# Moments and normalisation of half the tokens, one tile at a time over 90 units, and the last chunks' powers overlapped

### Which function is being tuned?

```python
def _layernorm(x, axis=-1, eps=1e-05):
    m = jnp.mean(x, axis=axis, keepdims=True)
    v = jnp.var(x, axis=axis, keepdims=True)
    return (x - m) / jnp.sqrt(v + eps)

def _L0_attn_ref(x, W_qkv, b_qkv, W_out, b_out):   # 16 heads of 8, scores with a bias by distance
    ...
    probs = jax.nn.softmax(scores + bias[None], axis=-1)
    ...
    return out @ W_out.T + b_out

def _L0_ffn_ref(x, centroids, expert_biases, Ws_up, Ws_down, W_up, W_down):
    ...
    shared = jax.nn.silu(xf @ Ws_up) @ Ws_down
    aff = xf @ centroids.T
    _, idx = jax.lax.top_k(aff + expert_biases, 8)
    ...
    h = jax.nn.silu(jnp.einsum('td,edf->etf', xf, W_up))      # 64 experts, 64 hidden numbers each
    y = jnp.einsum('etf,efd->etd', h, W_down)
    routed = jnp.einsum('etd,te->td', y, cw)
    return (shared + routed).reshape(B, S, D)

x = _layernorm(x + _L0_attn_ref(x, ...), axis=-1)
x = _layernorm(x + _L0_ffn_ref(x, ...), axis=-1)
```

### Which lines change?

For the first half the four tiles of a chunk are no longer taken together. `bn_stats` goes by one tile in every second unit (q from 6 to 36), `bn_aggr` by two tiles in every second unit (q from 38 to 52), the variance at q = 54, the Newton step at q = 62, eight units behind the request for the power, and the normalisation by one tile on each of ScalarE and VectorE in every third unit (q from 66 to 87). For the second half, the transposes of its first chunk are issued ahead of the last matmuls down; the Newton step of chunks 4 and 5 stands behind the moments of chunk 6, and their normalisation on VectorE stands between the request for the last power and its Newton step.

```diff
@@ TensorE
+                if v == UNITS + DOWN_LAG - 1:
+
+                    finish(1, 0)
                 if v >= DOWN_LAG:
                     down(v - DOWN_LAG)
-            for q in range(4):
+            for q in range(1, 4):
                 finish(1, q)
@@ ScalarE
-                if 14 <= q < 18:
-                    if q == 14:
+                if 66 <= q < 90 and q % 3 == 0:
+                    if q == 66:
                         act.wait_ge(rstd_done, 5)
-                    norm(q - 14)
+                    i = (q - 66) // 3
+                    t = 4 * (i // 2) + i % 2
+                    last = nc.scalar.activation(x1[:, t, :], x1[:, t, :], ACT.Identity,
+                                                bias=shift[:, t:t + 1], scale=rstd[:, t:t + 1])
+                    if i % 2:
+                        last.then_inc(normed_a, 1)
@@ VectorE
                 if 2 <= q < 6:
                     take_sum(q - 2)
-                elif 6 <= q < 10:
-                    link(statistics(q - 6))
-                    link(aggregate(q - 6))
-                elif q == 12:
-                    inverse_std(4, slice(0, 16))
-                elif 14 <= q < 18:
-                    normalise_tiles(range(4 * q - 54, 4 * q - 52))
+                elif 6 <= q < 38 and q % 2 == 0:
+                    t = (q - 6) // 2
+                    link(nc.vector.bn_stats(stats[:, t, :], x1[:, t, :]), False)
+                elif 38 <= q < 54 and q % 2 == 0:
+                    dve.wait_ge(dve_chain, steps[0])
+                    for t in range(q - 38, q - 36):
+                        link(nc.vector.bn_aggr(mean_var[:, t, :], stats[:, t, :]), False)
+                elif q == 54:
+                    dve.wait_ge(dve_chain, steps[0])
+                    variance(slice(0, 16))
+                elif q == 62:
+                    newton_step(4, slice(0, 16))
+                elif 66 <= q < 90 and q % 3 == 0:
+                    i = (q - 66) // 3
+                    t = 4 * (i // 2) + 2 + i % 2
+                    last = nc.vector.tensor_scalar(x1[:, t, :], x1[:, t, :], mean_var[:, t, 0:1], rstd[:, t:t + 1],
+                                                   ALU.subtract, ALU.mult)
+                    if i % 2:
+                        last.then_inc(normed_d, 1)
...
                 link(statistics(c))
                 link(aggregate(c))
                 if c % 2:
-                    inverse_std(5 + (c - 5) // 2, slice(4 * c - 4, 4 * c + 4))
-            for c in range(4, 8):
+                    variance(slice(4 * c - 4, 4 * c + 4))
+                if c == 6:
+                    newton_step(5, slice(16, 24))
+            for c in range(4, 6):
+                normalise_tiles(range(4 * c + 2, 4 * c + 4))
+            newton_step(6, slice(24, 32))
+            for c in range(6, 8):
                 normalise_tiles(range(4 * c + 2, 4 * c + 4))
```

### What did one profiled run look like?

The page is one execution under the profiler, slowest core; times in us unless marked ns, Lnnn a source line. Parts: engine busy times, 40 slices in busy tenths (PEclk is TensorE's granted clock), DMA queues, the critical chain, the costliest instruction groups (busy, mean ns, idle before and its releaser), DMA issues. The chain is left out here.

```text
span 1157.8 us, 22928 instructions
## 1 busy us (share of the span) xinstructions
PE 1073.0 (93%) x7560; PEld 570.5 (49%) x7560; DVE 1037.4 (90%) x2015; ACT 932.7 (81%) x1780; POOL 307.4 (27%) x453
## 2 busy tenths in 40 slices
PE   6669999999999999999999997699999998999993
PEld 3223333333333333333333333478888875788882
DVE  3679999999999999999999995889999988999996
ACT  6448888888888888888888886488888877888883
POOL 3513444644344444434433342200000001000001
PEclk9769999999999999999999999699999999999997
DMA  5762445343444334343432101356666644666661
GB/s 173 226 163 75 132 133 147 111 120 102 118 110 115 110 103 109 106 120 112 117 103 78 35 19 45 116 206 230 237 243 240 232 146 181 228 232 238 243 215 37
DMA packets 89123, 167.99 MB, mean 145 GB/s; under 512 B 21029, under 2 KB 52773, under 8 KB 80293
## 3 DMA queue, kind: packets, MB, share of 16 engines
q1 hardware_dynamic: 88072, 165.72, 45.2%
q10 hardware_dynamic: 932, 0.80, 0.2%
HBM read 138.95 MB, written 26.74 MB: 143 GB/s over the span
## 5 line engine op out<-in xcount | busy, mean ns | idle before, releaser
L1185 DVE CUSTOM_DVE_ANT_0 junk<-ring_a,corr_add_sb 128x1024 bf16<-128x1024 f32 x512 | 601.8, 1218 | 40.3 <-PE ring_a L723 29.4
L1053 ACT ACTIVATE probs<-banks 128x512 f32<-128x512 f32 x1024 | 537.3, 604 | 95.7 <-PE banks L753 84.9
L753 PE MATMUL banks<-stack 60*128 60x128 bf16 (+3 forms) x1792 | 315.8, 290 | 9.0 <-DMA stack<-max_rows 6.3
L1494 POOL TENSOR_TENSOR probs<-probs,corr_mul_sb 128x256 f32<-128x256 f32 x256 | 186.8, 730 | 390.9 <-ACT probs L1053 390.4
L769 PE MATMUL banks<-probs,v_stage 128*32 128x512 f32 x2048 | 273.6, 606 | 2.5
L753 PEld LDWEIGHTS banks<-stack 60*128 60x128 bf16 x1792 | 128.7, 94 | 286.7 <-ACT probs L1053 253.8
L710 PE MATMUL ring_a<-stack 58*128 58x512 bf16 x512 | 200.6, 393 | 13.7 <-DVE row_max L1185 12.2
L913 PE MATMUL banks<-x_hi,w_two 128*128 128x512 f32 x528 | 210.2, 399 | 0.0
L723 PE MATMUL ring_a<-stack 58*128 58x128 bf16 (+2 forms) x1280 | 202.4, 256 | 0.0
L1365 DVE TENSOR_TENSOR hid_w<-cb,hid 128x512 f32<-128x512 f32 x256 | 177.3, 693 | 26.5 <-ACT hid L1108 1.2
L1108 ACT ACTIVATE hid<-banks 128x512 f32<-128x512 f32 x264 | 158.3, 600 | 50.0 <-PE banks L913 49.9
(11 more groups left out here) (100 smaller groups left out, 635.9 us busy)
## 6 DMA issues: line engine op xcount, KB each, us to landing
cb<-cw_dram SPq DMA_DIRECT2D x64, 1024.0 KB, 5.0
part_raw<-w_dram SPq DMA_DIRECT2D x66, 256.0 KB, 5.0
stack<-k_dram SPq DMA_DIRECT2D x94, 96.0 KB
stack<-k_dram SPq DMA_DIRECT2D x31, 288.0 KB
w_dram<-part_raw SPq DMA_DIRECT2D x33, 256.0 KB, 3.6
u_dram<-part_raw SPq DMA_DIRECT2D x32, 256.0 KB, 3.0
stack<-q_dram SPq DMA_DIRECT2D x30, 192.0 KB
stack<-q_dram SPq DMA_DIRECT2D x90, 64.0 KB
```

The source lines that it names most:

```text
L753: last = nc.tensor.matmul(banks[:, entry % 3, 128 * lo:128 * lo + width], stack[64 * kh:64 * kh + ROWS_B, n % 3, kc:kc + 128], stack[64 * ...
L1053: nc.scalar.activation(probs[:, s % NP_SLOTS, i, :], banks[:, b_entry["st", s, i] % 3, :], ACT.Exp).then_inc(st_free, 1)
L1185: nc.vector.tensor_tensor_reduce(out=junk[:, entry % 2, :], in0=ring_a[:, entry % 2, :], in1=corr_add[:, h, 896 - 128 * qt:896 - 128 * qt ...
L1494: nc.gpsimd.tensor_tensor(blk, blk, mul, ALU.mult).then_inc(diag_done, 1)
```

### How fast was the old version?

| what | before |
|---|---|
| time, median of three runs | 1161.62 us (1159.55 to 1161.69) |
| time of the profiled execution | 1159.66 us |
| its span in the profile | 1157.8 us |
| mean granted TensorE clock, as a share of full speed | 0.962 |
| busy: PE, VectorE, ScalarE, GpSimd | 93%, 90%, 81%, 27% of the span |
| `low` operations started in 14 us, from 1009 to 1121 us | 10 in each stretch |
| the same, in the three stretches from 939 to 981 us | 7, 5, 9 |
| chain that ended last, first piece of the tail | last matmuls down at 1135.87 us |

### What did the forecast say?

The prediction took TensorE to set the pace in quiet stretches and VectorE at the start of the half. From 1161.6 us, gains of about 9 and 3.2 us gave 1149.4 us; forecast 1149.5 us, between 1147 and 1153.5 us.

### Did it help?

The kernel now needs 1.2% less time.

| what | before | changed |
|---|---|---|
| time, median of four runs each, same chip | 1160.59 us (1159.36 to 1161.69) | 1147.78 us (1144.47 to 1148.94) |
| ratio of the times, 95% interval | | 0.9882 [0.9863, 0.9901] |
| time of the profiled execution | 1159.66 us | 1144.47 us |
| its span | 1157.83 us | 1142.67 us |
| start of the half (copy of unit q = 0) | 938.48 us | 936.02 us |

The change is 1.2% faster; 0.9882 of 1160.59 us is 1146.9 us. The last-but-one set of matmuls down starts in the kernel before at 1135.87 us, the time that the table of its profile gives for the first piece of the tail. Of the 15.2 us between the two spans, 2.46 us arose ahead of the half, where the two programs do the same; the change itself gave 8.51 us in the half and 4.19 us at the end, 12.7 us in all.

What follows compares the result with a forecast made beforehand.

Steps and rivals of the forecast that it cites:

- The term for the end: End of the program: shorter first wait, normalisation of chunks 4 and 5 and earlier transposes together gain about 3.2 us.
- the reasoning behind the half: Second half: some 8.5 us of VectorE's work spread over about 85 units with 0.10 us free each; gain about 9 us.
- 10.3 us of loss: Units 0 to 20 of the half: loss from moments, power wait with Newton step, normalisation and recovery, out of 13.2 us.
- crowded units: In the half after the change: the Newton step and a few overfull units should still cost about 1.5 us.
- TensorE alone as the one that sets the pace: Quiet stretch of the second half: TensorE busy all 14 us, ten units of 1.40 us; VectorE busy 12.98 us.
- The wait for the power: Start of the half: VectorE's wait of 3.01 us, part of the 10.3 us lost, is removed by the change.
- the earlier transposes: End of the program: issuing transposes earlier brings about 0.8 us.
- the first power: End of the program: the first wait for a power, 1.75 us, goes.
- ScalarE's four tiles: End: half of 2.14 us of normalisation moves into the second wait, but these tiles end last, keeping half that gain.
- The starting point: Whole kernel before the change: 1161.6 us, from which the gain of 12.2 us was subtracted.
- The way to the other side: Whole kernel: insertions stall both engines by their full length and TensorE's clock falls, giving about 1165 us; slower 0.04.

### Why was the prediction off, and where it held?

1149.5 us was forecast, 1147 to 1153.5 us. The median, 1147.78 us, lies in that range, and the ratio times the median of before on the same chip, 1146.9 us, a tenth of a microsecond under it. 12.1 us of gain were forecast; the medians differ by 12.8 us.

Two steps failed. The term for the end was too small: it put nothing down for the stores, and releasing them in two pairs took 1.11 us off. And the reasoning behind the half, a balance of VectorE's extra work against its free time summed over 85 units, was wrong, although its number came near: pieces of 1.31 us cost 1.12 us each even with eleven quiet units between them.

**The main cause.** A unit of the second half takes 1.40 us on TensorE, which is busy all the time, and as much on VectorE: from `weigh` to the point where a piece of extra work can start pass 1.21 us, and then the next `weigh` waits about 0.19 us, until the `low` in front of it is done. What decides is how long a single piece holds VectorE between two units. A piece that fits into these 0.19 us costs nothing; a longer one costs its length less 0.19 us, and since no stretch of units in these runs went faster than about 1.40 us a unit, the later units do not give it back. Five pieces show it, with lengths from the start of the piece to the next `weigh`:

| piece | length, us | the unit's excess over 1.40, us |
|---|---|---|
| statistics of one tile (changed kernel) | 0.20 | 0.02, given back by the next unit |
| normalisation of one tile (changed kernel) | 0.26 | 0.07 |
| Newton step, power ready (changed kernel) | 0.83 | 0.64 |
| moments of one chunk of four tiles (before) | 1.31 | 1.12 |
| variance, wait for the power and Newton step (before) | 4.02 | 3.83 |

The kernel before paid 4 x 1.13 us for the moments, 3.83 us for the wait with the Newton step, and about 1.9 us in the units of normalisation and recovery, 10.2 us in all. The changed one pays 0.64 us for the Newton step, about 0.5 us for eight single tiles of normalisation and 0.33 us for one gap on VectorE. The difference, 8.7 us, is within 0.2 us of the measured 8.51 us of the half; the cause of that gap is not known. The two large items were tried by themselves: with the moments of each chunk put back into one piece the half became 4.34 us longer, and with the wait put back 4.72 us longer.

**The half: forecast about 9 us, measured 8.5.** That 10.3 us of loss sat in the first twenty units and could go was right (10.2 went). About 1.5 us were expected to come back in crowded units, and the pieces that did come to 1.5 us; but 0.33 us of them are the gap, which nobody had in mind, so that this agreement is partly luck. The reasoning behind the sum was not right. It set 8.5 us of work against 85 units with 0.10 us free in each, as a balance over the whole stretch. The 0.10 us came from VectorE's busy time, 12.98 us for ten units; but an operation's record overlaps the next one's start, and by the starts 0.19 us are free. And free time doesn't add up across units, because it is a wait inside each unit and not a reserve: with four pieces of 1.31 us twelve units apart, where either figure leaves 1.2 us or more between two pieces, every piece still cost 1.12 us, and just behind one the next `weigh` waited for the `low` in front of it with its input ready for 1.65 us. What helped was that a tile's statistics, 0.20 us, fit the free time of one unit. Whether they would fit as well in every unit, and not only in every second one, was not tried; nor was a third buffer, which would let a `weigh` start before that `low` is done. The forecast also named TensorE alone as the one that sets the pace; in the quiet units VectorE's own chain takes the same 1.40 us, and no run here tells which of the two is the slower.

**The wait for the power.** The forecast had it as one of the items to go; taken away alone in the kernel before, with the rest still bunched, it gave 3.44 us over the first twenty units and 1.91 us over the half. Put back alone into the changed kernel it cost 4.72 us. Of the 2.8 us between 1.91 and 4.72, TensorE's clock explains about 0.9 us. The wait leaves TensorE dry for 3.5 us, and the granted clock falls behind it. Where the units are otherwise free this costs 1.17 us; in the kernel before it cost about 0.3 us, since its low stretch fell on units that VectorE made 1.72 us long anyway. Most of the rest, about 1.7 us, are short gaps on VectorE of unknown cause, four in the kernel before with the wait taken away and one in the changed kernel with it put back. The clock in the kernel before, by stretches of 2 us (the first number behind ACT's and POOL's busy time):

```profile
964.00:966.00 2.00, 0.40 (x2) 0.00 (x0) 0.19 (x2) 0.00 (x0) 1.75 (x1) 1.00 0.94 389
966.00:968.00 2.00, 0.04 (x1) 0.04 (x1) 1.80 (x5) 0.66 (x2) 0.00 (x0) 1.00 0.52 201
968.00:970.00 2.00, 2.00 (x6) 1.57 (x7) 1.99 (x5) 1.71 (x4) 0.00 (x0) 0.59 0.00 0
970.00:972.00 2.00, 2.00 (x7) 1.57 (x6) 2.00 (x5) 2.00 (x5) 0.00 (x0) 0.56 0.00 0
972.00:974.00 2.00, 2.00 (x10) 1.63 (x9) 2.00 (x6) 1.94 (x5) 0.00 (x0) 1.00 0.37 106
```

TensorE was busy for 0.44 us of the 4 us from 964 to 968 us, and the next 4 us were granted 0.59 and 0.56 of full speed, mostly the lower of its two levels, 1.2 GHz of 2.4; then 1.00. The Trainium skill, page "TensorE: Matmul & The Clock Gate", Part 1, names these two levels, the lower one for a TensorE that has been idle; the trace agrees. TensorE's pauses of 0.5 to 0.9 us for the moments did not lower the clock, which was 1.00 there.

**The end: forecast 3.2 us, measured 4.2.** This is the term that was mis-sized. Up to the last normalisation the forecast held: 0.77 us from the earlier transposes (forecast 0.8), 1.81 us from the first power (1.75 forecast), 0.49 us because ScalarE's four tiles end before VectorE's eight did (about 0.5 forecast); 3.07 us together, where the forecast's own terms add up to 3.1 and were put down as 3.2. Not forecast was that releasing the stores in two pairs takes 1.11 us off what follows: from the last normalisation to the end of the program 2.87 us instead of 3.99. With VectorE's normalisation of chunks 4 and 5 moved back behind the last power, so that the four stores go out together, this became 3.99 us again.

**The starting point.** The sum started from 1161.6 us, a median of three; beside the changed kernel the one before took 1160.59 us. That is 1.0 us of the 2.6 between 1149.5 and 1146.9; the end adds 1.0, the half takes back 0.5. About 1.0 us more is not the change's at all: the half and the end gave 12.7 us, from 1160.59 us to 1147.9, inside the range, while the ratio stands for 13.7. The low end of the range lay 2.5 us below the forecast, too little room for runs of one kernel that differ by 4.5 us (1144.47 to 1148.94 us).

**The way to the other side.** It assumed that every inserted operation would stall TensorE by its full length. A tile's statistics cost nothing and a tile's normalisation 0.07 of its 0.26 us, so it did not come about; the granted clock stayed at 1.00 through the whole half.

### What carries over to other kernels?

Where one engine sets the pace and a second is nearly as busy, measure how long the second is free within one round (here 0.19 us of 1.40, from starts of instructions and not from busy time), and cut side work into pieces of that size, one to a round or two; a larger piece costs its excess at once, here also with the pieces twelve units apart. A small result fetched from a slow engine should be asked for rounds ahead, since the pause can lower TensorE's clock on top of its length (here by 1.17 us on top of 3.83). At the end of a program, results that are ready early should be released early: two stores that went out while the last tiles were still being computed took 1.11 us off the end here.

### What did the runs show of the hardware that was not expected?

- Small operations on VectorE were no dearer alone than in a row: four statistics of 128x128 in a row took 0.90 us from the first start to the aggregation's start, 0.22 us each, and behind a single one the next operation started after 0.20 us. The Trainium skill, page "VectorE: DVE Perf Modes", section "The TRN2 errata", says that a fixed latency is exposed between instructions, so that many small tiles pay it once each, and advises tiles of at least 512 elements. The change leaves one instruction for each tile, as before, so by that rule setting the tiles apart should cost nothing, and the trace agrees; larger tiles were not tried.
- In the kernel with the wait hidden and all else as before, VectorE paused for 0.46 to 0.47 us at units 24, 56, 88 and 120, every 32 units, with no other engine seen to hold it; the changed kernel has one such gap, at unit 32, and the kernel before shows none from unit 20 on. They cost about 0.35 us each. What causes them was not tried and stays open.
